# The front of a selective scan's second program: one ScalarE table set, the step sizes direction by direction, the last direction's products on GpSimd

**Profile.** One profiled execution on the slowest core, in us unless ns is written; L12 is line 12 of the kernel. 1 busy time (PEld: TensorE's weight loads), 2 busy tenths in 40 slices (PEclk: granted clock), 3 DMA queues, 4 the chain that ended last, 5 costly groups with the idle time before them and its releaser, 6 DMA issues. The chain is left out here.

```text
span 1064.3 us, 17931 instructions
## 1 busy us (share of the span) xinstructions
PE 895.1 (84%) x6186; PEld 593.8 (56%) x6186; DVE 809.3 (76%) x1719; ACT 581.4 (55%) x983; POOL 492.1 (46%) x499
## 2 busy tenths in 40 slices
PE   8769999995989977666778758999999978857995
PEld 3323333334559942223335337898889955657995
DVE  6479999997476358999996688678888677484666
ACT  2765455330357635676776444677667337256662
POOL 0006666664026607785872002367777600015773
PEclk8889999998899976555555768999999989879998
DMA  5067666533000046000000046499998178112564
GB/s 136 1 179 184 168 164 170 148 73 88 2 1 2 2 133 137 1 1 1 0 1 2 0 130 176 141 260 265 253 270 245 59 207 216 52 21 67 184 221 158
DMA packets 73018, 120.19 MB, mean 113 GB/s; under 512 B 24704, under 2 KB 47632, under 8 KB 72928
## 3 DMA queue, kind: packets, MB, share of 16 engines
q1 hardware_dynamic: 68080, 108.85, 38.5%
q0 software_dynamic: 4848, 10.20, 2.8%
HBM read 90.83 MB, written 19.40 MB: 104 GB/s over the span
## 5 line engine op out<-in xcount | busy, mean ns | idle before, releaser
L463 POOL TENSOR_TENSOR hC<-hs,Cb 128x1024 f32<-128x1024 f32 x47 | 110.8, 2358 | 126.6 <-DVE hs L502 126.6
L502 DVE TENSOR_TENSOR_SCAN hs<-ps_l,dBu 128x1024 f32<-128x1024 f32 x48 | 109.9, 2290 | 2.8 <-ACT ps_l L594 1.2
L662 PE MATMUL ps_l<-hC,selT 128*96 128x512 f32 x192 | 93.3, 609 | 1.5 <-POOL hC L463 1.5
L594 ACT ACTIVATE ps_l<-d_sp,Am 128x1020 f32<-128x1020 f32 x48 | 53.5, 1115 | 71.5 <-DVE hs L502 71.3
L647 PE MATMUL ps_l<-du,sel 96*128 96x512 f32 x192 | 90.5, 593 | 1.4 <-DVE dBu L495 1.4
L2175 POOL DMA_INDIRECT scratch_y<-m_o,m_xg x42 | 69.1, 1644 | 9.6 <-issue 9.6
L786 POOL TENSOR_TENSOR n_Pl<-n_PT,n_Ph 128x352 f16<-128x352 f32 x48 | 40.8, 854 | 66.1 <-ACT n_Ph L914 48.7
L2238 DVE TENSOR_TENSOR m_h_lo<-m_h,m_h_hi 128x512 f16<-128x512 f32 x62 | 42.8, 691 | 35.4 <-POOL m_h_hi L2152 32.3
L1771 PE MATMUL ps_l<-q_xi,identh 128*128 128x512 f16 x48 | 28.6, 596 | 48.5 <-POOL q_qi L1265 25.2
L2568 PE MATMUL ps_m<-m_wd_hi,m_h_hi 128*128 128x192 f16 x248 | 62.6, 252 | 5.8 <-DVE m_h_lo L2238 3.6
L2152 POOL CAST m_h_hi<-m_h 128x512 f16<-128x512 f32 x50 | 40.8, 815 | 55.1 <-DVE m_h L2227 55.0
(11 more groups left out here) (595 smaller groups left out, 3008.5 us busy)
## 6 DMA issues: line engine op xcount, KB each, us to landing
d_sp<-scan_d SPq DMA_DIRECT2D x48, 512.0 KB, 4.6
m_sta<-in_m_ua SPq DMA_DIRECT2D x25, 512.0 KB, 4.4
m_stb<-in_m_ub SPq DMA_DIRECT2D x50, 256.0 KB, 5.7
m_std<-in_m_dn SPq DMA_DIRECT2D x25, 384.0 KB, 6.8
gw_dn_in<-gw_dn SPq DMA_DIRECT2D x10, 576.0 KB
scratch_x<-zero SPq DMA_DIRECT2D x1, 4416.0 KB, 16.5
m_xg<-scratch_x SPq DMA_DIRECT2D x21, 193.0 KB, 5.9
gw_dn_in<-in_g_dn SPq DMA_DIRECT2D x5, 576.0 KB, 9.9
```

Source lines behind the costliest of these rows:

```text
L463: pool.tensor_tensor(hC[:, n % 2, :], hs[:, n % 2, :], Cb[:, which(n), :], ALU.mult).then_inc(weighted, 1)
L502: v.tensor_tensor_scan(hs[:, n % 2, ::step], dA(n)[:, ::step], dBu[:, n % 2, ::step], 0.0, ALU.mult, ALU.add).then_inc(scanned, 1)
L594: act.activation(dst[:, :, o:o + L - 1], d_sp[:, n % NSP, :].rearrange("p (b t) -> p b t", t=L)[:, :, o:o + L - 1], ACT.Exp, scale=Am[:, c ...
L662: mm = pe.matmul(ps[0:DI, 6 + half, :], selT[:, n % NG, :], hC[:, n % 2, half * BANK:(half + 1) * BANK], start=(n == STEPS), stop=(m == ST ...
```

**Timings so far.**

| what | us |
|---|---|
| median of three runs (lowest, highest) | 1062.25 (1059.97, 1064.69) |
| the profiled execution: its time | 1066.19 |
| the profiled execution: span from first to last instruction | 1064.3 |
| second program, start to first scan instruction (31.96 to 74.05) | 42.09 |
| the loop's scans and products to DVE's last L509 | 167.6 |
| the rest of the kernel after it | 822.6 |

**Task.**

```python
x_hwwh = jnp.stack([x_flat, x_t], 1)                     # rows, columns
xs = jnp.concatenate([x_hwwh, jnp.flip(x_hwwh, -1)], 1)  # 4 directions, 96 channels, 256 steps per image
x_dbl = jnp.einsum('bkdl,kcd->bkcl', xs, x_proj_w)
dts, Bs, Cs = jnp.split(x_dbl, [R, R + N], axis=2)       # N = 16 states
dts = jnp.einsum('bkrl,kdr->bkdl', dts, dt_projs_w)
dts = jax.nn.softplus(dts + dt_projs_b[None, :, :, None])
As = -jnp.exp(A_logs).reshape(K, DI, N)
# scan: h = h * exp(d * A) + (d * u) * B;  y = sum over the states of h * C
```

**Change tried.** One set that holds both Exp and Ln is loaded at the head of ACT's second program. The order on ACT, DVE and PE is rewritten so that directions overlap. The first direction's softplus on DVE now stands ahead of the X additions, and its products right behind them. PE computes the raw steps of the first two directions ahead of the `zb` matmuls. The two products of the last direction move from DVE to POOL, with semaphores of their own, `d_last` and `du_last`. SP's last store and PE's last direction wait for these.

```diff
             @block.sync
             def _(sync):
                 def store(i):
-                    sync.wait_ge(d_ready, i + 1)
+                    if i == KD - 1:
+                        sync.wait_ge(d_last, 1)
+                    else:
+                        sync.wait_ge(d_ready, i + 1)
...
             @block.gpsimd
+                last = KD - 1
+                pool.wait_ge(logged, KD)
+                pool.wait_ge(soft_vec, 3 * KD)
+                pool.tensor_tensor(dd[:, last, :], dd[:, last, :], du[:, last, :], ALU.add).then_inc(d_last, 1)
+                pool.wait_ge(d_last, 1)
+                pool.wait_ge(ordered, 1)
+                pool.tensor_tensor(du[:, last, :], dd[:, last, :], xc[:, ORDER[last] % 2, :], ALU.mult).then_inc(du_last, 1)
...
             @block.vector
-                v.wait_ge(loaded_s, 112)
-                for q in range(NT // 2):
...
-                for i in range(KD):
...
-                v.wait_ge(soft_vec, 3 * KD)
-                v.wait_ge(ordered, 1)
-                for i, k in enumerate(ORDER):
...
+                softplus(0)
+                v.wait_ge(loaded_s, 112)
+                for q in range(NT // 2):
+                    v.wait_ge(shifted, q + 1)
+                    v.tensor_tensor(X[:, 2 * q:2 * q + 2, :], X[:, 2 * q:2 * q + 2, :],
...
+                v.wait_ge(ordered, 1)
+                products(0)
+                softplus(1)
+                softplus(2)
+                products(1)
+                softplus(3)
+                products(2)
...
             @block.scalar
+                act.preload_act_table_set("natural_log_exp_and_others")
+                act.wait_ge(loaded_p, 64)
+                softplus(0)
+                act.activation(Am[:, :], Alog[:, :], ACT.Exp).then_inc(A_done, 1)
+                act.wait_ge(A_done, 1)
+                act.activation(Am[:, :], Am[:, :], ACT.Copy, scale=-1.0).then_inc(A_done, 1)
+                softplus(1)
+                log(0)
+                softplus(2)
+                take(0, 0)
+                take(0, 1)
+                log(1)
+                softplus(3)
+                take(1, 0)
+                take(1, 1)
+                log(2)
+                take(2, 0)
+                take(2, 1)
+                log(3)
+                take(3, 0)
+                take(3, 1)
...
             @block.tensor
+                steps_of(0)
+                steps_of(1)
+                pe.wait_ge(loaded_s, 112)
+                for t in range(NT):
...
+                steps_of(2)
+                for j in range(2):
+                    pe.wait_ge(x_added, 2 * j + 2)
+                    rows_of(0, j)
+                steps_of(3)
                 for i in range(1, KD):
                     for j in range(2):
                         rows_of(i, j)
...
-                        pe.wait_ge(du_ready, n // NG + 1)
+                        if n // NG == KD - 1:
+                            pe.wait_ge(du_last, 1)
+                        else:
+                            pe.wait_ge(du_ready, n // NG + 1)
```

More of the change, by code:

```diff
@@ L254, in scan_layer @@
         spread_d = [S(f"spread_d{j}") for j in range(NSP)]
+        d_last, du_last = S("d_last"), S("du_last")
         started, dA_done, du_bc, dBu_done, scanned, weighted, y_added, y_out, weighted_last = (
@@ L469, in _, with softplus @@
                 v.reciprocal(qw["rc"][:], qw["sc"][:]).then_inc(q_inverse, 1)
-                v.wait_ge(loaded_s, 112)
-                for q in range(NT // 2):
-                    v.wait_ge(shifted, q + 1)
-                    v.tensor_tensor(X[:, 2 * q:2 * q + 2, :], X[:, 2 * q:2 * q + 2, :],
-                                    ps[:, 4 + q, 0:2 * C].rearrange("p (a c) -> p a c", a=2), ALU.add).then_inc(x_added, 1)
-                for i in range(KD):
+                def softplus(i):
                     v.wait_ge(soft_act, 3 * i + 3)
@@ L482, in _, with products @@
                     v.tensor_tensor(du[:, i, :], du[:, i, :], ex[:, i % 2, :], ALU.subtract).then_inc(soft_vec, 1)
-                v.wait_ge(soft_vec, 3 * KD)
-                v.wait_ge(ordered, 1)
-                for i, k in enumerate(ORDER):
+                def products(i):
+                    v.wait_ge(soft_vec, 3 * i + 3)
                     v.wait_ge(logged, i + 1)
@@ L488, in _ @@
                     v.wait_ge(d_ready, i + 1)
[L489 removed]
+                    v.tensor_tensor(du[:, i, :], dd[:, i, :], xc[:, ORDER[i] % 2, :], ALU.mult).then_inc(du_ready, 1)
+                softplus(0)
[3 more added lines that the diff above has]
+                    v.tensor_tensor(X[:, 2 * q:2 * q + 2, :], X[:, 2 * q:2 * q + 2, :],
+                                    ps[:, 4 + q, 0:2 * C].rearrange("p (a c) -> p a c", a=2), ALU.add).then_inc(x_added, 1)
+                v.wait_ge(ordered, 1)
[5 more added lines that the diff above has]
+                products(2)
                 for n in range(N):
@@ L544, in take, with softplus @@
                     act.activation((Bb, Cb)[j][:, ORDER[i], :], banks(4 + 2 * j, 6 + 2 * j), ACT.Copy).then_inc(bc_sb, 1)
-                act.wait_ge(loaded_p, 64)
-                for i, k in enumerate(ORDER):
+                def softplus(i):
+                    k = ORDER[i]
                     act.wait_ge(raw, i + 1)
@@ L555, in _, with log @@
                     act.activation(ex[:, i % 2, :], ex[:, i % 2, :], ACT.Exp, scale=-1.0).then_inc(soft_act, 1)
[L556 to L562, removed]
+                def log(i):
                     act.wait_ge(soft_vec, 3 * i + 2)
                     act.activation(dd[:, i, :], dd[:, i, :], ACT.Ln).then_inc(logged, 1)
-                for i in range(1, KD):
-                    for j in range(2):
-                        take(i, j)
+                act.preload_act_table_set("natural_log_exp_and_others")
[19 more added lines that the diff above has]
+                take(3, 1)
                 def integer(w, i):
@@ L614, in rows_of, with steps_of @@
                     mm.then_inc(bc_ps, 1)
-                for i, k in enumerate(ORDER):
+                def steps_of(i):
+                    k = ORDER[i]
                     if k % 2:
@@ L624, in _ @@
                     mm.then_inc(raw, 1)
[L625 to L634, removed]
+                steps_of(0)
+                steps_of(1)
+                pe.wait_ge(loaded_s, 112)
+                for t in range(NT):
+                    mm = pe.matmul(ps[:, 4 + t // 2, (t % 2) * C:(t % 2 + 1) * C], tile(zb, t), w_out[:, :],
+                                   start=True, stop=True)
+                    if t % 2:
+                        mm.then_inc(shifted, 1)
+                steps_of(2)
[3 more added lines that the diff above has]
+                steps_of(3)
                 for i in range(1, KD):
```

**Forecast.** The loop is bound by DVE at about 3.5 us a round, so only the front counts: first scan at 63.7 instead of 74.05, gain 10.3. 1062.25 - 10.3 = 1051.9, predicted 1052, range 1048.5 to 1058.

**Outcome.** The kernel now needs 1.0% less time.

| | before | changed |
|---|---|---|
| median, us | 1064.33 | 1051.47 |
| lowest to highest, 8 runs each | 1057.45 to 1066.91 | 1050.18 to 1059.23 |
| second program, start to first scan, us | 42.09 | 31.19 |
| loop, first scan to DVE's last product, us | 167.02 | 167.02 |
| the rest behind it, us | 823.2 | 821.6 |

The ratio is 0.990 with a 95% interval of 0.9867 to 0.9932, so a gain of some 7 to 14 us. The forecast was 1052, and its range 1048.5 to 1058. The last three rows come from the profiled executions. The first two of them are differences of start times in DVE's timeline: its first instruction of the second program, its first scan, and its products behind the last scan. The third is what is left of the span. (The loop is counted here to the start of the first of the two last products, and the 167.6 of the table of before to the second.)

The account below looks back on a forecast made before the run.

Parts of the forecast that it names:

- The place of the gain: Second program's front: first scan at 63.7 instead of 74.05, gain 10.3 us; the loop keeps 167.6.
- The opening: Start of ACT's second program: the 1.28 us load fits in ACT's wait for PE; DVE's first softplus starts at 39.04.
- the rival of a set that is not shared: ACT's front: six loads, 7.7 us, stay between Exp and Ln; gain about 4.7, time 1057.5; chance 0.04.
- DVE's order: DVE's front, priced by rows: softplus(0) to 42.16, additions to 44.56, on to products(2) ending at 61.09.
- the X additions: DVE's front, behind softplus(0): four additions at 0.60 us each, from 42.16 to 44.56.
- The chain that ends the front: ACT's softplus(3) from 50.1, take(1,0) to 54.2, takes 56.2 to 61.3 paced by PE at 1.71, scan at 63.7.
- PE's gap: PE idle 2.2 us before direction 2; rival: clock falls, costing 2.7 us, time 1054.6; chance 0.13 including the opening.
- My argument that the clock had fallen only after 3.1 us of idle time: PE before the change: idle from 52.62, clock fell at about 55.8, 3.1 us later, against 2.2 us idle now.
- Transfers: SP's spreads go out at 48.8, 13.6 us before the first decay where 10.9 is enough; spread 4's queueing costs nothing.
- POOL's products: POOL, end of front: two products of 2.36 us, counted from 61.1; `du_last` at 65.8, nothing lost.
- POOL waits, DVE does not: POOL beside DVE's products(2): POOL held, DVE not lengthened; rival POOL holds DVE: gain 9.1, time 1053.1, chance 0.05.
- The drain: ACT table switches: the skill counts about 1.38 us on top of the load; forecast left it out, following the row.

Follow-up runs that it names:

- a kernel whose gap was no longer: Changed kernel with POOL's first product also waiting until DVE has finished products(2); front 32.88 us in both profiles.
- a gap of 3.69 us: Changed kernel with PE's rows of B for direction 2 also waiting for the first operation of DVE's softplus(3); front 36.31 us.
- one of 2.48: Changed kernel with ACT's two takes of direction 1 ahead of its softplus(3); front 35.41 us.
- the other two kernels: Kernel before with only POOL's products moved, front 41.90 us; changed kernel with ACT's takes of direction 1 ahead of softplus(3), front 35.41 us.
- the kernel with seven loads: Changed kernel without the load of the common set; front 41.38 us, ratio 0.9987 to the kernel before.

**Why the prediction was right, point by point.**

**The place of the gain.** The front was forecast at 63.7 - 31.96 = 31.7 us and took 31.19. The loop kept its 167.02 us. The gain is 10.9 us of front where 10.3 was forecast. That the median came within 0.5 us of the forecast is partly luck. The kernel before had a median of 1064.33 us over eight runs and not the 1062.25 of the three from which the forecast started. The medians lie 12.9 us apart, and the 2.0 us beyond the front are not explained.

**The opening.** The load ran in ACT's wait for PE, as said. With the set present there is no other load in the front, so the rival of a set that is not shared did not occur. The two loads that counted in the old order gave 2.32 us when taken alone.

**DVE's order.** The term that was mis-sized is the X additions: 0.60 us each, from a row of two that was paced by PE. They took 1.94 us for four, 0.5 less, and that 0.5 us went through the whole chain. Relative to the program's start the last take came at 60.30 - 31.56 = 28.74 us instead of 29.34. DVE's first softplus also came 0.2 us sooner, 38.45 - 31.56 = 6.89 us into the program instead of 7.08. The other terms held to about 0.15: the `zb` matmuls 2.77 us (2.8 forecast), the last take to the scan 2.44 (2.41).

**The chain that ends the front.** It is the forecast one: DVE's softplus(1) ends at 49.0, ACT's softplus(3) starts at 49.11, take(1,0) at 52.06, PE's rows at 53.13, takes at 55.15 and 56.87, the last at 60.30, and L515 comes last.

**PE's gap.** It was 1.65 us instead of 2.2, and the clock stayed up in both profiles. The rival was sized at 2.7 us, and it is real. It cost 1.7 us in both profiles of a kernel whose gap was no longer, 3.1 with a gap of 3.69 us and 3.5 with one of 2.48. So that the clock stayed up was in part luck too, and worth 1.7 us. My argument that the clock had fallen only after 3.1 us of idle time was too comfortable. It fell behind 1.54 to 1.64 us in three profiles here, and it did not behind 1.64 and 1.65 us in three others.

**Transfers.** They cost nothing, as forecast. The first four spreads were issued at 47.67 us (48.8 forecast), the fifth at 62.61 behind the store of the last direction, and the loop kept its time.

**POOL's products.** They are worth 0.90 us. I read the earlier trace rows as "POOL waits, DVE does not". That was wrong as a rule. The runs show that each can hold the other. The Trainium skill, "SBUF — State Buffer", "Who interferes with whom", says that the port pair the two share is an exclusive lock and that the order of issue decides who blocks; POOL's 3.32 us here, DVE's 3.37 and 3.25 above agree. In the changed kernel DVE's last product was issued at 58.80 and POOL's at 58.92. Had the order been the other way, DVE would have been held, by what the other two kernels show; this kernel was not run in that order. From their 3.25 us I estimate that DVE's product would have ended at about 62.1, 0.8 us after L515 was due. I had POOL's `du_last` at 33.8 us into the program, and it came at 33.1 (62.31 + 2.35 - 31.56).

**What was not forecast** is how the parts depend on each other. The set alone gives 2.3 us of front, everything but the set 0.7, and both 10.9. In the new order Exp and Ln alternate, so without the common set it pays for six loads in the path: the order uses up its own gain. My rival for a missing set expected 4.7 us to be left, because it counted loads and not PE's idle time. The expectation before the run, which counted both, was 0.3 us off.

**The drain.** The Trainium skill, "ScalarE: Activation LUTs", "What ACT_TABLE_LOAD costs", gives about 1.38 us more for a switch than the load. No run here shows it: in the kernel with seven loads the Exp starts 0.02 us after its load ends.

**What to carry to other kernels.**

An order that alternates two activation functions and a table set that holds both are one change: try them together, since each alone gave about a fifth of the gain or less. Where the engine that ends a stage is part of a shuttle, price its idle time twice, once as time and once as what its clock does behind it. Before two-operand work is moved to GpSimd next to two-operand work on VectorE, look at which of them is issued first: in the changed kernel 0.12 us lay between the two, and in the kernels with the other order DVE's product took 3.25 us or more instead of 1.22.

**What the runs showed of the hardware.**

- POOL's product of 96x1024 took 2.35 us free and 3.32 behind a DVE product of two SBUF operands; a DVE product took 1.22 us free and up to 3.37 behind POOL's. DVE's scan and L515, which take one operand from PSUM, ran at 2.29 and 0.68 us beside POOL's products.
- TensorE's granted clock fell to 0.50 behind idle times of 1.54, 1.64 (twice), 2.48, 3.69 and 4.84 us, and stayed at 1.00 behind 1.65 and 1.64 us in two profiles of the changed kernel and 1.64 us in that of the kernel without POOL's products. PE's instructions up to that point are the same in the five profiles with 1.64 and 1.65 us.
- Matmuls on zeros (128x384, f16, 0.16 us each) kept the clock at 1.00 in the places of two idle times of 4.8 us, behind which it is 0.50 without them. In the place of the 1.65 us nothing is shown, since it was 1.00 there without them too.
